# Scatters of 128 lanes instead of 125, and 208 columns of a list placed by TensorE instead of 224

## What was changed

The two lists in HBM get 3 x 400 spare rows behind their slots. The scatters read all 128 partitions: lanes 125 to 127 hold zeros as values and the numbers of spare rows as places, which POOL writes at the start (two memsets and two iotas over partitions 96 to 127, before DVE fills the rows up to 124; DVE waits for that once). 208 columns of the list by source are placed by products and 192 by scatters.

```diff
@@ -36,13 +36,14 @@
 UNITS = -(-MOST // RING) * RING
 BLOCKS = UNITS * G
 EC = E // P
+SPARE = (128 - P) * EC
 HW = 8
 EA = 64
 AK = 96
 REC = HW + EA
 CH = 8
 CJ = 20
-KP = 224
+KP = 208
 PR = 8
 HALF = 10
 MHEAD = 80
@@ -134,8 +135,9 @@
           L3_gnn_oe, L3_gnn_W2e, L3_gnn_b2e, L3_gnn_W1n, L3_gnn_b1n, L3_gnn_gn, L3_gnn_on, L3_gnn_W2n,
           L3_gnn_b2n, out):
 
-    by_dst = nc.dram_tensor("by_dst", (128 * BLOCKS, REC), F32, kind="Internal").ap()
-    by_src = nc.dram_tensor("by_src", (128 * BLOCKS, 1), F32, kind="Internal").ap()
+    to_dst = nc.dram_tensor("by_dst", (128 * BLOCKS + SPARE, REC), F32, kind="Internal").ap()
+    to_src = nc.dram_tensor("by_src", (128 * BLOCKS + SPARE, 1), F32, kind="Internal").ap()
+    by_dst, by_src = to_dst[0:128 * BLOCKS, :], to_src[0:128 * BLOCKS, :]
     rows_h = nc.dram_tensor("rows_h", (N + 128, AW), F32, kind="Internal").ap()
     spill = nc.dram_tensor("spill", (128 * UNITS, G * AW), F32, kind="Internal").ap()
     rows = nc.dram_tensor("rows", (N, D), F32, kind="Internal").ap()
@@ -259,7 +261,10 @@
         LOC = SH[:, 0:BLOCKS]
         list_i = DH[:, 0:BLOCKS].bitcast(I32)
         place_of = {"dst": BT[0:P, 10 * EC:11 * EC].bitcast(I32), "src": BT[0:P, 11 * EC:12 * EC].bitcast(I32)}
-        record = BT[0:P, 12 * EC:12 * EC + 2 * CH * REC].rearrange("p (s j c) -> p s j c", s=2, c=REC)
+        lanes_value = BT[:, HW * EC:(HW + 1) * EC]
+        lanes_of = {"dst": BT[:, 10 * EC:11 * EC].bitcast(I32), "src": BT[:, 11 * EC:12 * EC].bitcast(I32)}
+        lanes_record = BT[:, 12 * EC:12 * EC + 2 * CH * REC].rearrange("p (s j c) -> p s j c", s=2, c=REC)
+        record = lanes_record[0:P]
         AT = 12 * EC + 2 * CH * REC
         count = sb("count", [P, T])
         units_i = BT[:, AT + T:AT + 2 * T].bitcast(I32)
@@ -282,6 +287,7 @@
         pairs_blank = sem("pairs_blank")
         pad_out = sem("pad_out")
         slots_blank = sem("slots_blank")
+        lanes_blank = sem("lanes_blank")
         placed = sem("placed")
         attr_landed = [sem(f"attr_landed{r}") for r in range(2)]
         scattered = [sem(f"scattered{r}") for r in range(2)]
@@ -561,6 +567,7 @@
                              ).then_inc(spilled[r], 16)
                 if isinstance(v, int) and v == EARLY - 1:
                     sp.wait_ge(placed, 2)
+                    sp.wait_ge(lanes_blank, 4)
                     for k in range(2):
                         load_records(k, k)
 
@@ -650,6 +657,14 @@
                       allow_small_or_imprecise_dtypes=True).then_inc(consts, 1)
             pool.iota(LOC, pattern=[[0, BLOCKS]], base=0, channel_multiplier=1,
                       allow_small_or_imprecise_dtypes=True).then_inc(slots_blank, 1)
+            pool.wait_ge(slots_blank, 1)
+            pool.memset(lanes_value[96:128, :], 0.0).then_inc(lanes_blank, 1)
+            pool.wait_ge(lanes_blank, 1)
+            pool.memset(lanes_record[96:128], 0.0).then_inc(lanes_blank, 1)
+            pool.wait_ge(lanes_blank, 2)
+            for name in ("src", "dst"):
+                pool.iota(lanes_of[name], pattern=[[1, EC]], base=128 * BLOCKS - P * EC, channel_multiplier=EC
+                          ).then_inc(lanes_blank, 1)
             pool.iota(IOTAH[:, :], pattern=[[1, BLOCKS]], base=0, channel_multiplier=0,
                       allow_small_or_imprecise_dtypes=True).then_inc(consts, 1)
             pool.iota(IOTAB[:, :], pattern=[[1, 128]], base=0, channel_multiplier=0,
@@ -668,11 +683,12 @@
                                pattern=[[1, 128]], channel_multiplier=-1).then_inc(consts, 1)
 
             pool.wait_ge(placed, 1)
+            pool.wait_ge(lanes_blank, 4)
             pool.wait_ge(pairs_blank, 16)
             for k in range(KP, EC):
                 pool.indirect_dma_start(
-                    by_src, bass.IndirectOffsetOnAxis(ap=place_of["src"][:, k:k + 1], axis=0),
-                    value[:, k:k + 1], None).then_inc(pairs_out[(k - KP) // CH % 2], 16)
+                    to_src, bass.IndirectOffsetOnAxis(ap=lanes_of["src"][:, k:k + 1], axis=0),
+                    lanes_value[:, k:k + 1], None).then_inc(pairs_out[(k - KP) // CH % 2], 16)
 
             def scatter_records():
                 pool.wait_ge(placed, 2)
@@ -683,8 +699,8 @@
                     for j in range(CH):
                         k = v * CH + j
                         pool.indirect_dma_start(
-                            by_dst, bass.IndirectOffsetOnAxis(ap=place_of["dst"][:, k:k + 1], axis=0),
-                            record[:, r, j, :], None).then_inc(scattered[r], 16)
+                            to_dst, bass.IndirectOffsetOnAxis(ap=lanes_of["dst"][:, k:k + 1], axis=0),
+                            lanes_record[:, r, j, :], None).then_inc(scattered[r], 16)
 
             def gather(name, table, width, index):
 
@@ -957,6 +973,7 @@
             dve.wait_ge(blanked, 4)
             dve.memset(flat[:, 0:22 * REC].rearrange("p (j c) -> p j c", c=REC)[:, :, 0], -1.0).then_inc(blanked, 1)
             dve.wait_ge(slots_blank, 1)
+            dve.wait_ge(lanes_blank, 4)
             dve.tensor_copy(flat[:, 0:22 * REC].rearrange("p (j c) -> p j c", c=REC)[:, :, 1], LOC[:, 0:22]).then_inc(blanked, 1)
 
 
```

## The program it belongs to

```python
edge_index = jnp.stack([src, dst])
h = jnp.maximum(_layernorm(x, axis=-1), 0.0)
x = x + _L0_gnn_ref(h, L0_gnn_W, L0_gnn_a_l, L0_gnn_a_r, src, dst)          # sums by src, reads rows of dst
h = jnp.maximum(_layernorm(x, axis=-1), 0.0)
x = x + _L1_gnn_ref(h, edge_index, edge_weight, L1_gnn_W1, L1_gnn_b1, L1_gnn_W2, L1_gnn_b2)   # by dst, rows of src
h = jnp.maximum(_layernorm(x, axis=-1), 0.0)
x = x + _L2_gnn_ref(h, edge_index, edge_attr_64, ...)                        # by dst
h = jnp.maximum(_layernorm(x, axis=-1), 0.0)
x = x + _L3_gnn_ref(h, edge_attr_3, src, dst, ...)                           # by dst, three steps
```

## Where the time went without the edit

| what | us |
|---|---|
| median of 3 runs | 5776.06 (5773.29 to 5779.61) |
| the profiled execution's own time | 5776.31 |
| span in the profile | 5774.6 |
| PE busy | 4091.6 (71%) |
| DVE busy | 3882.8 (67%) |
| POOL busy | 3644.4 (63%) |
| ACT busy | 2430.0 (42%) |

### Profiler output for the unedited kernel

One profiled execution on the slowest core, in us unless ns is written; L12 is line 12 of the kernel. 1 busy time (PEld: TensorE's weight loads), 2 busy tenths in 40 slices (PEclk: granted clock), 3 DMA queues, 4 the chain that ended last, 5 costly groups with the idle time before them and its releaser, 6 DMA issues.

```text
span 5774.6 us, 102912 instructions
## 1 busy us (share of the span) xinstructions
PE 4091.6 (71%) x20576; PEld 2844.0 (49%) x20577; DVE 3882.8 (67%) x12620; ACT 2430.0 (42%) x7048; POOL 3644.4 (63%) x3671
## 2 busy tenths in 40 slices
PE   4766666888656666777477776777777777777775
PEld 2225555665435444444254444655555555555553
DVE  8998876777755556333556666677766777567774
ACT  1139887773322221000121112555555555555554
POOL 3767767887757773777357770477715777167770
PEclk6786656778778887666699997999989999999998
DMA  6127666666575653333144450366625666156660
GB/s 210 20 79 214 205 188 173 151 149 164 116 151 182 184 183 96 105 105 105 49 112 132 131 131 28 116 183 182 182 63 147 182 181 181 48 164 181 181 182 28
DMA packets 631299, 802.97 MB, mean 139 GB/s; under 512 B 314714, under 2 KB 469587, under 8 KB 631152
## 3 DMA queue, kind: packets, MB, share of 16 engines
q0 software_dynamic: 172672, 419.96, 26.6%
q1 hardware_dynamic: 393688, 294.33, 17.5%
q10 hardware_dynamic: 64792, 87.10, 5.4%
HBM read 637.90 MB, written 160.91 MB: 138 GB/s over the span
## 4 chain that ended last, share of the span: by engine, by line
DVE 25%; issue 21%; POOL 18%; PE 14%; DMA 10%; ACT 5%; DVEq 5%; ACTq 0%; SPq 0%; POOLq 0%
POOL gat L708 18%; DVE msg L1602 6%; PE ps L1674 6%; DVE small L1594 6%; DMA gat<-rows,DIDX 6%; PE ps L1728 4%; DVEq L378 3%; ACT small L933 3%; DVE KEEP L1166 2%; DMA gat<-rows_h,SIDX 1%; PE ps L1664 1%; ACT msg L843 1%; DVE wide L1284 1%; PE ps L1772 1%; DMA gat<-spill 1%
## 5 line engine op out<-in xcount | busy, mean ns | idle before, releaser
L708 POOL DMA_INDIRECT gat<-rows,DIDX x2640 | 2514.3, 952 | 1538.5 <-issue 723.4
L1195 DVE TENSOR_TENSOR ACC<-ps,ACC 125x256 f32 (+2 forms) x1540 | 635.8, 413 | 848.3 <-PE ps L1728 599.4
L1728 PE MATMUL ps<-msg,ohw 128*125 128x258 f32 (+1 forms) x3520 | 1012.3, 413 | 8.8 <-ACT ohw L923 8.3
L1728 PE MATMUL ps<-gat,oh 128*125 128x256 f32 x1760 | 705.3, 541 | 387.4 <-DMA gat<-rows,DIDX 277.6
L1728 PEld LDWEIGHTS ps<-gat,oh 128*125 128x125 f32 x1760 | 412.2, 259 | 607.6 <-issue 317.6
L1728 PEld LDWEIGHTS ps<-msg,ohw 128*125 128x125 f32 x3520 | 642.5, 203 | 93.1 <-ACT ohw L923 12.1
L1870 PE MATMUL ps<-BT,DH 125*128 x1320 | 368.1, 279 | 401.9 <-DVE msg L1602 277.2
L843 ACT ACTIVATE msg<-oh,gat 128x125 f32<-128x125 f32 x1760 | 521.3, 385 | 241.6 <-DMA gat<-rows_h,SIDX 197.4
L923 ACT ACTIVATE ohw<-DH,small 128x125 f32<-128x125 bf16 x1320 | 454.6, 392 | 338.6 <-DVE small L1589 338.6
L685 POOL DMA_INDIRECT by_dst<-BT x400 | 499.4, 1248 | 126.3 <-issue 120.1
L929 ACT ACTIVATE msg<-msg 128x512 f32<-128x512 f32 x660 | 415.8, 630 | 375.4 <-DVE msg L1602 375.4
(11 more groups left out here) (293 smaller groups left out, 6861.6 us busy)
## 6 DMA issues: line engine op xcount, KB each, us to landing
DH<-turned_of SPq DMA_DIRECT2D x660, 192.0 KB
spill<-gat SPq DMA_DIRECT2D x220, 260.0 KB, 3.0
gat<-spill ACTq DMA_DIRECT2D x220, 260.0 KB
gat<-rows,DIDX POOLq DMA_INDIRECT x2640
turned_of<-msg SPq DMA_DIRECT2D x220, 192.0 KB, 2.1
by_dst<-msg SPq DMA_DIRECT2D x20, 792.0 KB, 17.1
ohT<-by_dst SPq DMA_DIRECT2D x220, 64.0 KB, 2.1
BT<-in_edge_attr SPq DMA_DIRECT2D x50, 250.0 KB
```

What stands on the lines that cost most here:

```text
L708: pool.indirect_dma_start(gat[:, r, g, 0:width], None, table, bass.IndirectOffsetOnAxis(ap=index[:, v * G + g:v * G + g + 1], axis=0)).the ...
L1195: dve.tensor_tensor(A[:, bass.ds(t * aw, width)], psum[6 + r % 2][0:P, 0:width], A[:, bass.ds(t * aw, width)], ALU.add).then_inc(acc_done, 1)
L1728: ins = pe.matmul(psum[6 + r % 2][0:P, 0:width], lhs(g), rhs(g), start=(g == 0), stop=(g == G - 1))
```

## On the chip

Change in run time: -0.47%.

The changed kernel takes 5746.35 us (median of 6 runs, 5739.26 to 5758.14) against 5774.92 us before (6 runs, 5771.83 to 5779.61): the ratio is 0.9953, 95% interval 0.994 to 0.9965. The profiled execution took 5745.12 us, its span is 5743.3 us.

What follows compares the result with a forecast made beforehand. Two POOL scatters bound two stretches, with DVE's loop setting the end of the scatters by source. Terms 11 + 17 + 2 - 4 = 26 us gave 5750 us, range 5732 to 5771.

Steps and rivals of the forecast that it cites:

- Scatters of 128 lanes run at the gathers' pace: POOL's scatters by source and of records: 1.25 us each instead of 1.50, ending near 328 and 1475 us.
- the other side: Strongest rival, scatters by source: direction costs the time, 192 x 1.50 us end at 372 us, kernel about 5780 us.
- the end near 1475 us: Record scatters: 400 x 0.25 = 100 us less, ending near 1475 us instead of 1584, off the path.
- The reason, an odd lane count: POOL's scatters: 125 lanes take 1.19 us against a gather's 0.95 because the count is odd, not because of the direction.
- 11 us at the first gather: DVE's one-hot loop before POOL's first gather: 16 columns saved at 0.735 us, 11.8 us, of which 11 counted.
- 17 us in the first weighted layer: Start of the first weighted layer: list's second half read earlier leaves its first 58 gathers alone, 17 us won.
- 2 us before that layer: Before the first weighted layer: DVE without scatters beside it, 2 us won.
- 4 us lost in attention: End of attention: the list's small packets now meet its last reloads, 4 us lost.

## Afterwards

### Why the prediction came out near, and where its steps missed

The main cause of the gain is the count of lanes in the scatters (a lane is one partition of an indirect transfer). POOL spends 0.958 us on a record scatter of 128 lanes and 1.187 us on one of 125, and the same kernel with 128 lanes and all 224 columns left on PE took 5744.35 us, the time of the whole change (5746.35 us; 5775 us before). The columns alone, with 125 lanes, made it 5783.9 us. The forecast, 5750 us in 5732 to 5771, held the time. Of its sum, 11 + 17 + 2 - 4 = 26 us, two terms were mis-sized (the first gather, 11 forecast and 21.2 measured; the first weighted layer, 17 and 14.6), one had the other sign (attention, 4 us lost forecast and 10.1 won), and the 13 us given back behind that layer were missing.

- **Scatters of 128 lanes run at the gathers' pace.** Right for the records (0.958 us). Beside DVE's one-hot rows the scatters by source took 1.07 us, one each 1.38 us, so they ended at 343 us and not near 328 (the forecast's own sum, 84 + 240 us, is 324); that was still ahead of DVE. What the forecast saw on the other side, 192 scatters at the old pace to 372 us, came about with 125 lanes (372.5 us), though DVE then waited 12.0 us for the list and not 3. The stretch of the record scatters became 84 us shorter (624.2 to 540.4 us) and not 100, since POOL now stood idle for 21.1 us until their records were loaded (6.3 us before); it also started 17 us earlier, so the end near 1475 us came out at 1483.
- **The reason, an odd lane count.** Half wrong. The direction of the transfer was not the reason (a gather of 128 lanes took 0.946 us in the median, a record scatter of 128 lanes 0.958), but oddness isn't either: 128, 126, 125 and 127 lanes took 0.954 (shortest), 0.985, 1.187 and 2.546 us. Why they stand in this order is not shown by a run; the four durations are.
- **11 us at the first gather.** It was 21.2 us. The forecast took DVE's loop at 0.735 us a column and let only the 16 columns count. In the kernel before, each scatter held DVE up: in every second column the one-hot rows were stretched, one from 0.30 to 0.74 us, and two columns took the scatter's 1.49 us (the lines below). With 128 lanes it is POOL that waits (1.07 us instead of 0.95) and DVE runs undisturbed at (351.5 - 208.7) / 207 = 0.690 us a column. With the lanes alone the first gather came 10.3 us earlier, the columns added 10.9. Beside each other both engines had longer instructions (0.30 to 0.74 us on DVE, 0.95 to 1.07 us on POOL); through what they stretch each other is not shown by a run. Two columns and the start of the next in the kernel before:

```profile
329.88 0.74 DVE L1166 TENSOR_SCALAR KEEP<-IOTAB,Y 125x128 f16<-125x128 bf16 x1
330.10 0.55 DVE L1168 TENSOR_SCALAR KEEP<-IOTAB,Y 125x128 f16<-125x128 bf16 x1
330.32 0.44 DVE L1165 TENSOR_SCALAR KEEP<-ACC,Y 125x440 f16<-125x440 f16 x1
330.68 0.30 DVE L1166 TENSOR_SCALAR KEEP<-IOTAB,Y 125x128 f16<-125x128 bf16 x1
330.90 0.30 DVE L1168 TENSOR_SCALAR KEEP<-IOTAB,Y 125x128 f16<-125x128 bf16 x1
331.12 0.32 DVE L1165 TENSOR_SCALAR KEEP<-ACC,Y 125x440 f16<-125x440 f16 x1
331.37 0.74 DVE L1166 TENSOR_SCALAR KEEP<-IOTAB,Y 125x128 f16<-125x128 bf16 x1
```

- **17 us in the first weighted layer**, because the list is no longer read beside its first gathers. 14.6 us in the traces, and the mechanism holds: with only the reading of the list put back to its old time, the kernel took 5757.08 us, 10.7 us more, and the layer's gathers 565.5 us instead of 553.6.
- **2 us before that layer**, because DVE has no scatters beside it. 2.5 us (84.8 to 82.3 from the end of attention to the layer's first gather), but the reason is not shown: with the columns alone, where 36 record scatters still run in that stretch, it took 82.7 us, and in the kernels where none do 81.7 to 83.5 us.
- **4 us lost in attention**, because the list's small packets would meet its last loads. The wrong sign: the second pass became 10.1 us shorter, with the list read inside it, and no loss from the small packets shows. About half of the gain is the lanes: at the same mean granted clock the pass was 4.6 to 6.6 us shorter with 128-lane record scatters than with 125 lanes, in three pairs of kernels. The rest goes with the clock of the two profiled executions (0.80 against 0.78). Through what the lanes act there is not shown.
- **Nothing forecast behind it.** 13 us were given back there: 3.6 us between the two weighted layers, which no run explains, and 9.2 us from the second weighted layer to the end, where the changed kernel took 3533.9 us against 3524.7 before and 3523.6 with 128 lanes and 224 columns. The cause of the latter is the place of the code of DVE and PE. With 48 tiny instructions on DVE and 32 on PE in place of those that the columns had taken away, that stretch took 3525.6 us, and the whole kernel 5736.21 us. Three kernels in which DVE's and PE's programs are those of the changed kernel and only a wait on SP or the lanes of POOL's scatters differ took 3535.4 to 3536.7 us, even the one whose first gather started 374 us later. In the second edge step DVE's pause at a turn of its loop was 2.22 to 2.23 us on average in these three and in the changed kernel, and 2.11 us with the code filled up (in the changed kernel 55.7, filled up 52.8 us over 25 turns), and POOL's gathers wait for that (558.4 and 556.1 us). In the third edge step the gathers took 560.5 and 556.5 us while the pause differed by 0.01 us, so something else in the loop counts there. What about the place matters stays open: with the columns alone DVE's program is shorter than the changed kernel's by a single wait, and there the pause was 1.98 us and the stretch 3525.5 us.

That the total came out within 4 us of the forecast owes much to chance: 10 us more at the first gather and 14 us more in attention were offset by the 13 us given back, 2.4 us less in the first weighted layer, and 4.2 us lost during attention's maxima. The maxima took 580.0 to 585.7 us in all eight kernels that were run, in no order of lanes or columns.

### What to carry to other kernels

Count the lanes of an indirect transfer before anything else: of the four counts tried 128 was the quickest, spare rows for three more lanes cost nothing visible and took a fifth off each scatter, while 127 lanes took 2.5 us each. When a transfer that is off the path ends sooner, look at what is queued behind it, since here the reading of a list that no longer fell on the first gathers was worth 10.7 us, as much as the quicker scatters were worth at the first gather (10.3 us). And a saving of a few us at one place is to be read at that place too: code taken out early made later loops slower by as much (11 us won by the 16 columns at the first gather, none of it left at the end).

### What the runs showed of the hardware

- An indirect scatter of 127 lanes landed after 5.5 us (median), of 125 after 2.6 and of 128 after 2.2 us, with one number of 4 bytes a lane; POOL was busy with one for 2.546, 1.187 and 1.072 us (median).
- DVE's one-hot rows and POOL's scatters fell into one beat beside each other: two columns to one scatter, at 1.49 us where POOL was the slower (125 lanes) and at 1.38 us where DVE was (128 lanes).
- A turn of DVE's loop in the edge steps leaves DVE idle for about 2.1 us; in the second step the median was 1.97 to 2.22 us between kernels whose loops are the same and stand at other places in the program.
